# Item share of the first attention layer: one product per group and a VectorE add, in place of a matmul per chunk

**Trace summary.** One profiled execution on the slowest core, in us unless ns is written; L12 is line 12 of the kernel. 1 busy time (PEld: TensorE's weight loads), 2 busy tenths in 40 slices (PEclk: granted clock), 3 DMA queues, 4 the chain that ended last, 5 costly groups with the idle time before them and its releaser, 6 DMA issues.

```text
span 1113.4 us, 16995 instructions
## 1 busy us (share of the span) xinstructions
PE 780.3 (70%) x3417; PEld 442.5 (40%) x3418; DVE 676.8 (61%) x2055; ACT 407.9 (37%) x909; POOL 809.2 (73%) x812
## 2 busy tenths in 40 slices
PE   3247886675765786678778767766677878767776
PEld 1124343353433444335344434434344544434443
DVE  7677766356564674756657574646666475756544
ACT  5214543333333343343434333333333333433333
POOL 6737777777777777777777777777777777777750
PEclk9668997779887878877887988778898777888877
DMA  4103411211111111111111111111111111111110
GB/s 136 26 11 25 25 26 24 26 28 24 26 25 25 26 25 26 25 27 26 24 27 26 26 25 26 24 26 26 24 27 24 26 25 26 24 26 24 25 23 0
DMA packets 42759, 30.37 MB, mean 27 GB/s; under 512 B 28848, under 2 KB 28992, under 8 KB 42752
## 3 DMA queue, kind: packets, MB, share of 16 engines
q0 software_dynamic: 25728, 26.40, 14.5%
q1 hardware_dynamic: 17024, 3.90, 1.6%
HBM read 29.79 MB, written 0.01 MB: 27 GB/s over the span
## 4 chain that ended last, share of the span: by engine, by line
POOL 42%; issue 23%; PE 5%; POOLq 4%; DVE 2%; ACT 1%; DMA 1%; DVEq 0%; ACTq 0%; SPq 0%
POOL hist_in L435 42%; POOLq L452 3%; DMA hist_in<-in_table,idx 1%; PE psL L668 1%; PE psL L740 1%; PE psT L656 1%; PE psL L673 1%; DVE hot L1115 0%; PE psL L747 0%; POOLq L457 0%; PE psS L769 0%; PE psV L723 0%; ACT h L544 0%; POOLq L450 0%; DVE prod L1049 0%
## 5 line engine op out<-in xcount | busy, mean ns | idle before, releaser
L435 POOL DMA_INDIRECT hist_in<-in_table,idx x804 | 801.9, 997 | 269.9 <-issue 241.6
L656 PE MATMUL psT<-cst,hist_pe 128*128 128x128 f32 x432 | 86.8, 334 | 168.3 <-ACT hist_pe L517 168.2
L668 PE MATMUL psL<-itemT,aw 128*128 (+1 forms) x216 | 161.6, 841 | 1.9 <-ACT itemT L528 1.2
L1040 DVE TENSOR_TENSOR pT<-psT,itemT 128x512 f32<-128x512 f32 x108 | 74.7, 692 | 139.4 <-ACT hT L559 125.1
L673 PE MATMUL psL<-hT,aw 128*128 128x512 f32 x216 | 150.9, 787 | 0.0
L1049 DVE TENSOR_TENSOR prod<-rows_x,e 128x585 f32<-128x585 f32 x108 | 83.3, 771 | 106.0 <-issue 56.3
L1054 DVE TENSOR_REDUCE rows_x<-prod 128x585 f32 x108 | 129.7, 1201 | 16.8 <-DVE prod L1049 12.2
L656 PEld LDWEIGHTS psT<-cst,hist_pe 128*128 128x128 f32 x432 | 54.9, 163 | 213.7 <-ACT hist_pe L517 194.2
L517 ACT ACTIVATE hist_pe<-hist_in 128x512 f32 (+1 forms) x108 | 67.6, 626 | 168.1 <-SPq L420 149.6
L740 PE MATMUL psL<-pT,aw 128*128 128x512 f32 x214 | 126.3, 675 | 4.0 <-DVE pT L1040 2.2
L747 PE MATMUL psL<-h,aw 128*64 128x256 f32 x428 | 73.6, 424 | 76.2 <-ACT h L544 76.2
(11 more groups left out here) (200 smaller groups left out, 1057.9 us busy)
## 6 DMA issues: line engine op xcount, KB each, us to landing
hist_in<-in_table,idx POOLq DMA_INDIRECT x804, 2.4
idx<-rows_all SPq DMA_DIRECT2D x108, 4.0 KB
hist_nat<-in_history SPq DMA_DIRECT2D x3, 500.0 KB, 6.0
mw<-in_mlp SPq DMA_DIRECT2D x1, 658.5 KB, 7.4
aw<-in_attention SPq DMA_DIRECT2D x1, 420.5 KB, 6.5
cst<-in_consts SPq DMA_DIRECT2D x1, 348.5 KB, 3.2
side_nat<-in_side SPq DMA_DIRECT2D x1, 272.0 KB, 6.7
hist_nat<-in_history SPq DMA_DIRECT2D x1, 100.0 KB, 2.5
```

The lines of the kernel that those rows point to most:

```text
L435: pool.indirect_dma_start(out=hist_in[:, p, j, :], out_offset=None, in_=a["table"], in_offset=bass.IndirectOffsetOnAxis(ap=idx[p][:, j:j + ...
L656: ins = pe.transpose(psT[:, q * P:(q + 1) * P], hist_pe[:, q * P:(q + 1) * P], ident)
L668: pe.matmul(psL1[:, :].rearrange("p (q n) -> p q n", q=PAIRS), w_item, item, start=True, stop=False)
L1040: dve.tensor_tensor(pT[:, :].rearrange("p (q n) -> p q n", q=PAIRS), psT[:, :].rearrange("p (q n) -> p q n", q=PAIRS), item, ALU.mult).the ...
```

**Timings so far.**

| what | before |
|---|---|
| median of three runs, us | 1108.54 (1106.11 to 1109.11) |
| profiled execution, us | 1115.64 |
| its span in the profile, us | 1113.4 |
| mean granted TensorE clock, share of full speed | 0.827 |
| busy, TensorE matmul, us | 780.3 (70%) |
| busy, VectorE, us | 676.8 (61%) |
| busy, ScalarE, us | 407.9 (37%) |
| busy, GpSimd, us | 809.2 (73%) |
| share of the chain that ended last: GpSimd / issue / TensorE | 42% / 23% / 5% |

**Computes.**

```python
hist = hist_W[history_seq]
tb = jnp.broadcast_to(t, hist.shape)
feat = jnp.concatenate([hist, tb, hist * t, hist - t], axis=-1)
h = jax.nn.relu(feat @ aW0 + ab0)
h = jax.nn.relu(h @ aW1 + ab1)
scores = (h @ aW2 + ab2)[..., 0]
w = jax.nn.softmax(scores, axis=-1)
pooled = jnp.einsum('bl,bld->bd', w, hist)
```

**Modification.** The item's product with its weights is computed once per group into a 128x128 area, ScalarE adds the bias and keeps it in `item_term`. In each chunk psL1 now holds hist and product alone, VectorE adds `item_term` to it into `h1_sum` in SBUF, and ScalarE's relu reads `h1_sum`. VectorE does this add as its first work of each chunk.

```diff
             def keep_item(g):
                 act.wait_ge(item_turned, g + 1)
                 act.activation(itemT[:, bass.ds(g * P, P)], item_ps, ACT.Copy).then_inc(item_kept, 1)
+                act.wait_ge(term_done, g + 1)
+                act.activation(item_term[:, bass.ds(g * P, P)], item_ps, ACT.Identity, bias=b0).then_inc(term_kept, 1)
...
-                act.wait_ge(l1_done, t + 1)
-                act.activation(h1[:, :], psL1[:, :], ACT.Relu, bias=b0).then_inc(h1_ready, 1)
+                act.wait_ge(h1_summed, t + 1)
+                act.activation(h1[:, :], h1_sum[:, :], ACT.Relu).then_inc(h1_ready, 1)
...
                 pe.wait_ge(cd_ready, g + 1)
+                pe.wait_ge(term_kept, g + 1)
                 pe.transpose(item_ps, ui[:, D:3 * D], ident).then_inc(item_turned, 1)
-            def add_item(g):
-                item = itemT[:, bass.ds(g * P, P)].rearrange("p (o n) -> p o n", o=1).broadcast_to([P, PAIRS, P])
-                pe.matmul(psL1[:, :].rearrange("p (q n) -> p q n", q=PAIRS), w_item, item, start=True, stop=False)
+            def item_part(g):
+                pe.wait_ge(item_kept, g + 1)
+                pe.matmul(item_ps, w_item, itemT[:, bass.ds(g * P, P)], start=True, stop=True).then_inc(term_done, 1)
             def add_hist(t):
                 pe.wait_ge(hT_ready, t + 1)
-                pe.matmul(psL1[:, :], w_hist, hT[:, :], start=False, stop=False)
+                pe.matmul(psL1[:, :], w_hist, hT[:, :], start=True, stop=False)
...
                 if last:
                     turn_item(g + 1)
-                else:
-                    add_item(g)
...
                 if last:
-                    pe.wait_ge(item_kept, g + 2)
-                    add_item(g + 1)
+                    item_part(g + 1)
+                pe.wait_ge(h1_summed, t + 1)
                 add_hist(t + 1)
...
+            def add_item(g, t):
+                item = item_term[:, bass.ds(g * P, P)].rearrange("p (o n) -> p o n", o=1).broadcast_to([P, PAIRS, P])
+                dve.wait_ge(l1_done, t + 1)
+                dve.tensor_tensor(h1_sum[:, :].rearrange("p (q n) -> p q n", q=PAIRS),
+                                  psL1[:, :].rearrange("p (q n) -> p q n", q=PAIRS), item, ALU.add
+                                  ).then_inc(h1_summed, 1)
...
                     t = dve.snap(before + c)
                     half = dve.compute_val(dve.snap(t % 2))
+                    add_item(g, t)
                     go_on(t, half, dve.compute_val(dve.snap((t + 1) % 2)))
```

More of the change, by code:

```diff
@@ L215, in build @@
         h1 = sb("h1", [P, N])
+        h1_sum = sb("h1_sum", [P, N])
+        item_term = sb("item_term", [P, (G + 1) * P])
         h2 = sb("h2", [P, N // 2])
@@ L300, in build @@
         item_kept = sem("item_kept")
+        term_done = sem("term_done")
+        term_kept = sem("term_kept")
+        h1_summed = sem("h1_summed")
         last_l1 = sem("last_l1")
@@ L501, in _ @@
             act.sem_inc(cd_ready, 1)
+            act.sem_inc(term_kept, 1)
             act.wait_ge(weights_loaded, 16)
@@ L792, in _ @@
                 turn_item(z)
-                pe.wait_ge(item_kept, z + 1)
-                add_item(z)
+                item_part(z)
                 add_hist(z)
@@ L1148, in _ @@
                 last_chunk = load_last(dve, g)
+                dve.wait_ge(term_kept, g + 2)
+                add_item(g, before)
                 start = dve.compute_val(dve.snap(before % 2))
@@ L1183, in _ @@
                 half2 = dve.compute_val(dve.snap(t2 % 2))
+                add_item(g, t2)
                 go_on(t2, half2, dve.compute_val(dve.snap((t2 + 1) % 2)))
@@ L1209, in _ @@
                 half5 = dve.compute_val(dve.snap(t5 % 2))
+                add_item(g, t5)
                 go_on(t5, half5, dve.compute_val(dve.snap((t5 + 1) % 2)))
```

**Estimate beforehand.** The prediction took the gathers to bound the kernel, so chunk changes show only at the ends: about +2.5 us at the start, +0.9 us in the tail, perhaps 0.1 us in later groups, +3.5 us to 1112 us, range 1107.5 to 1119 us.

**Outcome.** New time over old: 1.0677, so slower.

The changed kernel took 1183.65 us (median of four runs, 1181.27 to 1183.87) against 1108.61 us before (median of four): a ratio of 1.0677, 95% interval 1.0656 to 1.0698. It is slower by 75 us, not by 3.5 us.

A forecast was written before the change was run, and what follows sets the result against it.

The forecast's parts named there:

- The gathers set the time: Whole span: 804 gathers of 0.997 us with about 0.30 us of issue between make about 1,043 of 1113.4 us.
- the middle is absorbed by the gathers: Between start and tail, longer chunks add no time, apart from perhaps 0.1 us at the start of a few later groups.
- A chunk in a backlog gets about 0.4 to 0.9 us longer: Chunks at the two ends: add of 0.69 us plus 0.1 to 0.2 us hand-over, less some 0.4 us of matmul.
- The 0.4 us taken off for the removed matmul: Each chunk at full clock: removing the 1.02 us item matmul returns only some 0.4 us, as it partly filled idle time.
- about +2.5 us: First group: four or five chunks, each 0.4 to 0.9 us longer, lengthen GpSimd's buffer wait at 119 us.
- together +0.9 us: Tail behind the last gather: one chunk at the lower clock about -0.5 us, the two behind it about +1.4 us.
- Four such chunks there would give back about 4 us: Both ends at the lower clock: matmul worth 1.9 us against a 0.7 us add, ending at 1104.5 us; chance of faster 0.09.

**Why the prediction was wrong.**

The main cause: taking the item matmul out of each chunk took away TensorE work that had kept its clock up (granted clock 0.827 before, 0.654 after), and the slowed matmuls together with the new 0.69 us add made the chunks slower than the gathers, which had set the time. With that one matmul put back and the add kept, the kernel took 1124.49 us and not 1183.65. Neither part does it alone. Four kernels, with one chunk in a backlog and the clock that it ran at, and a late group of six chunks:

| item matmul in the chunk | VectorE add | mean clock | one chunk, us | a group of six, us | time, us |
|---|---|---|---|---|---|
| in | out (before) | 0.827 | 5.20, upper | 56.8 | 1108.61 |
| out | out | 0.705 | 7.41, lower | 56.2 | 1106.05 |
| in | in | 0.818 | 6.07, upper | 61.3 | 1124.49 |
| out | in (the change) | 0.654 | 8.08, lower | 64.8 | 1183.65 |

The one chunk is an example: every kernel has some at either clock, and the first chunks of a group carry other work, so the group is the fairer measure. Most of the clock was lost with the matmul (0.827 to 0.705 without any add); the add alone cost 0.009 of it, and on top of the removal 0.051.

Removing the matmul alone changed the time by -3.3 us, which is not clear of noise (ratio 0.995 to 1.0004), putting the add in alone by +15.2 us (both against 1109.3 us before on the same chip), and both together by +75.0 us. The gathers set a floor of about 1.25 us each (0.94 us and 0.30 us between two), and lateness below it costs nothing. With both parts a group of six chunks took 64.84 us, in which GpSimd waited 8.56 us for row indices, so the gathers of that group needed 56.3 us. Above that each addition to a chunk counts in full. The room to that floor was 148.8 us in the kernel before: so long TensorE idled, after the start, for rows not yet gathered. An estimate: the add at the full clock, 0.87 to 1.03 us in each of 107 chunks, is 93 to 110 us, which fits in for the most part, if not in every group; the lower clock's further 2.01 us in each chunk that runs at it does not.

Point by point:

- "The gathers set the time": right for the kernel before, and it was taken as right for the kernel after. It was this step that failed most: "the middle is absorbed by the gathers". Only GpSimd's waits in the kernel before were read, not how much room the chunks had. TensorE's idle time for gathered rows fell from 148.8 us before to 11.2 us with the matmul put back and the add kept, and to 2.1 us in the changed kernel. Of the 66.0 us between the two profiled spans, 40.7 us are new waits of the gathers, 11.8 us longer gathers and 13.5 us the tail.
- "A chunk in a backlog gets about 0.4 to 0.9 us longer": the mechanism of the add was right. It was priced at 0.79 to 0.89 us with its hand-over, and with the clock held up by a matmul put back it cost 0.87 to 1.03 us (6.07 us against 5.20 and 5.04). The 0.4 us taken off for the removed matmul at the full clock no run shows alone. The second step that failed is here: the sum had no term for a fall of the clock. At the lower clock the chunk took 8.08 us, 2.88 us more than 5.20, and 2.01 us of that are the clock's (8.08 against 6.07). The hist matmul pair took 1.11 us at the upper of TensorE's two levels (2.4 GHz) and 2.07 us at the lower (1.2 GHz), the product pair 1.02 and 1.92 us.
- The start, where GpSimd waits for free chunk buffers, was put at "about +2.5 us": the four later waits of the first group sum to 10.56 us against 2.23 us before, +8.3 us. Right in kind, a third of the size.
- The tail behind the start of the last gather was put at "together +0.9 us": it grew by 13.5 us, from 34.7 to 48.2. The chunks were further behind by then, and their product matmuls followed one another after 10.30, 8.24 and 7.15 us (1131.09 to 1156.78 us), against 7.98 and 5.04 us before (1079.81 to 1092.83 us).
- "Four such chunks there would give back about 4 us", the way to a faster kernel: it took the low clock as a given and priced the removed matmul by it. At the low clock the change did make a chunk shorter, 8.22 us against 9.06 us in the same place of a group. But without that matmul more of the chunks ran at the low clock, and this cost more than the removal gave.

Which of the two it was, work or place, was settled by putting a matmul of the same size elsewhere: in the gap behind the product matmul, writing where it is overwritten. The clock was 0.814 and the time 1111.68 us, not to be told from that before (ratio 0.999 to 1.0032). So what the removed matmul had given was its work, and not its place; the gap was even the better place, by 12.8 us. The Trainium skill, TensorE: Matmul & The Clock Gate, What's actually happening, says that "the default state is throttled, and activity releases the throttle". The traces agree: clock 0.654 with the matmul out, 0.818 and 0.814 with it in either place.

That VectorE's order was to blame, our other theory, fell: with the add of each group's third chunk moved ahead of the sorts for the next group the kernel took 1175.9 us, 8 us less. The wait only moved to the weighted sum. The length of the add does count: cut from 0.69 to 0.17 us, by adding 8 columns in place of 512, it gave back 55.8 us.

Still open: the gathers themselves took 11.8 us longer, and this lies beside VectorE's weighted sum (27.2 us of added length there against 14.9 us before), but why more of them meet it was not tried. The matmul in its old place left 12.8 us more than the one in the gap at much the same clock. The trace shows a step about 1.0 us longer in the last chunk of a group (9.35 against 8.34 us); whether that is the whole of it was not tried either.

**What to carry to other kernels.**

Before taking work off TensorE, ask what its clock does without it: here 1.0 to 1.9 us of matmul per chunk, which seemed a saving, was holding most of the other matmuls at 2.4 GHz. When one engine sets a floor, work out how far the rest is below it, under the clock that it will have after the change, and not only that the floor engine never waits today; the idle time in which the rest waits for the floor engine is a first measure of it (148.8 us here, over 107 chunks); two changes that each cost 0 to 15 us cost 75 us together once they crossed it. An add moved onto an engine in the middle of a dependent chain should be priced at its full length plus the hand-overs, once per step.

**What the runs showed that was not expected.**

- Useless TensorE work paid: one discarded 128x512 matmul per chunk took the kernel from 1183.65 to 1111.68 us and the clock from 0.654 to 0.814.
- The clock fell with the matmul out even where the time did not change: 0.705 at 1106.05 us, against 0.827 at 1108.61 us. A low mean clock is a cost only where the chain through TensorE is the one that ends last. Nor does the mean clock rank the times: with only the third chunk's add moved it was 0.707 at 1175.9 us, and with the add cut to 8 columns 0.686 at 1127.81 us.
- After TensorE had waited 5.26 us for the relu, its matmuls ran at the lower level from 876.04 us to 905.51 us, through chunks with a further wait of 1.45 us each, and were at the upper level again at 906.95 us.
